# A causal attention stage on eight cores: the mask of the second scores moves from TensorE to VectorE, and copies change engines

### What does this kernel compute?

```python
q, k = gelu(rope(linear(x, wqr, bqr))), gelu(rope(linear(x, wkr, bkr)))   # split into 16 heads of 8
v = linear(gelu(linear(x, wkv, bkv)), wv, bv)
s = einsum('bqhd,bkhd->bhqk', q, k) * 8 ** -0.5
s = where(tril, s, -inf)
out = linear(einsum('bhqk,bkhd->bqhd', softmax(s), v), wo, bo)
```

### What does the change do?

The masking matmuls of the turned rounds are gone. DVE instead multiplies the diagonal blocks of each exponentiated round, in place and cut off above at 3.0e38, by a 0/1 tile (`shown`, two copies of `lowT`, in the first `probT` buffer). For that the two strips of the middle round change places, so that the diagonal blocks lie side by side. Weighted products wait for this product instead of the exponential. The first three turned rounds come one step earlier, and the last pairs' weighted products come one step after the turned round instead of two. Stacks 1 to 7 are all copied by ACT, and stack 3 is made after the first scores. The results (`wide_out`) of the last two groups are copied by DVE instead of ACT.

```diff
+        TURNED_STRIPS = [[(3, 0)], [(0, 0), (2, P)], [(1, 0)]]
...
+        def turned_step(r):
+            return r + LAG - 1 if r < 3 else r + LAG
+
+        TURNED_AT = {turned_step(r): r for r in range(ROUNDS)}
...
         def weighted_step(m):
 
-            return 3 * (2 * (m // 3) + 1) + m % 3 + LAG + WEIGHTED_LAG
+            return turned_step(3 * (2 * (m // 3) + 1) + m % 3) + (WEIGHTED_LAG if m // 3 < PAIRS // 2 - 1 else 1)
...
+        shown = probT[0][:, 0:2 * P]
...
+        def l1a_cut_own(eng, r):
+            n, x = r // 3, r % 3
+            tiles = len(STRIPS[x])
+            own = l1a_exp(n, x)[:, :, 0:P * tiles]
+            if r == 0:
+                eng.wait_ge(sig("l1a_constants"), L1A_CONSTANTS + 1)
+            eng.wait_ge(sig("self_exp"), r + 1)
+            eng.scalar_tensor_tensor(own, own, 3.0e38, shown[:, 0:P * tiles].unsqueeze(1).broadcast_to([P, 2, P * tiles]),
+                                     ALU.min, ALU.mult).then_inc(sig("l1a_own_cut"), 1)
...
         def stack_copier(n):
-            return "act" if n % 2 else "dve"
+            return "act" if n else "dve"
...
-            for n in range(4):
+            for n in range(3):
                 l1a_stack_pe(pe, n)
...
+                if step == 0:
+                    l1a_stack_pe(pe, 3)
                 if 1 <= step <= 3:
-                    pe.wait_ge(sig("l1a_stacked_act"), 2)
+                    pe.wait_ge(sig("l1a_stacked_act"), 3)
                     keep_clock_up(pe, 1, 7)
-                if 0 <= step - LAG < ROUNDS:
-                    l1a_turned_pe(pe, step - LAG)
+                if step in TURNED_AT:
+                    l1a_turned_pe(pe, TURNED_AT[step])
...
         def l1a_turned_pe(pe, r):
...
-            for b in range(2):
-                own = banks[:, b, :].rearrange("p (t q) -> p t q", t=NT)[:, 0:3 * len(strips) - 2:3]
-                nc.tensor.matmul(own, hidden16[:, :], ident16[:, :].unsqueeze(1).broadcast_to([P, len(strips), P]),
-                                 start=False, stop=False, skip_group_check=True)
...
         def l1a_weighted_pe(pe, m):
...
-            pe.wait_ge(sig("self_exp"), 3 * (2 * g + 1) + x + 1)
-            for i, at in STRIPS[x]:
+            pe.wait_ge(sig("l1a_own_cut"), 3 * (2 * g + 1) + x + 1)
+            for i, at in TURNED_STRIPS[x]:
...
         def l1a_act(act):
...
-            for n in (1, 3):
+            for n in (1, 2, 3):
                 l1a_stack_keep(act, act_copy, n)
...
                 for n in batches_at(step):
...
+                    if L1A_BATCHES[n][0] < 2:
+                        l1a_result_keep(act, act_copy, n)
...
         def l1a_dve(dve):
...
-            for n in (0, 2):
-                l1a_stack_keep(dve, nc.vector.tensor_copy, n)
+            l1a_stack_keep(dve, nc.vector.tensor_copy, 0)
...
+                if step - 1 in TURNED_AT:
+                    l1a_cut_own(dve, TURNED_AT[step - 1])
+                for n in batches_at(step):
+                    if L1A_BATCHES[n][0] >= 2:
+                        l1a_result_keep(dve, nc.vector.tensor_copy, n)
```

More of the change, by code:

```diff
@@ L1198, in round_len @@
             return sum(l1a_len(n) for n, _ in STRIPS[r % 3])
+        def turned_step(r):
+            return r + LAG - 1 if r < 3 else r + LAG
+        TURNED_AT = {turned_step(r): r for r in range(ROUNDS)}
         L1A_ORDER = []
-        for r in range(ROUNDS + LAG):
-            L1A_ORDER += [("max", r)] if r < ROUNDS else []
-            L1A_ORDER += [("turned", r - LAG)] if r >= LAG else []
+        for step in range(ROUNDS + LAG):
+            L1A_ORDER += [("max", step)] if step < ROUNDS else []
+            L1A_ORDER += [("turned", TURNED_AT[step])] if step in TURNED_AT else []
         def round_banks(kind, r):
@@ L1429, in l1a_pe @@
                     n = STACK_STEPS[step]
-                    pe.wait_ge(sig("l1a_stacked_" + stack_copier(n - 1 if n > 4 else 2)), (n + 1) // 2 if n > 4 else 2)
+                    pe.wait_ge(sig("l1a_stacked_act"), n - 1 if n > 4 else 2)
                     l1a_stack_pe(pe, n)
@@ L1460, in l1a_scores_pe @@
             if n < BY_SELECT:
-                pe.wait_ge(sig("l1a_stacked_dve"), n + 1)
-                pe.wait_ge(sig("l1a_stacked_act"), n + 1)
+                pe.wait_ge(sig("l1a_stacked_dve"), 1)
+                pe.wait_ge(sig("l1a_stacked_act"), 2 * n + 1)
             else:
@@ L1480, in l1a_turned_pe @@
             round_free_pe(pe, "turned", r)
-            banks, strips = round_banks("turned", r), STRIPS[r % 3]
+            banks, strips = round_banks("turned", r), TURNED_STRIPS[r % 3]
             for i, at in strips:
@@ L1516, in l1a_weighted_pe @@
                 pe.wait_ge(sig("self_v_kept"), 1)
-                pe.wait_ge(sig("l1a_stacked_act"), BY_SELECT)
-                pe.wait_ge(sig("l1a_stacked_dve"), BY_SELECT)
+                pe.wait_ge(sig("l1a_stacked_act"), 2 * BY_SELECT - 1)
             if x == 0 and g:
@@ L1558, in l1a_joined_act, with l1a_result_keep @@
             nc.scalar.activation(joined[:, 0, st.col:st.col + W], st.var, ACT.Copy).then_inc(sig("self_joined"), 1)
+        def l1a_result_keep(eng, copy, n):
+            g, tiles, weighted = L1A_BATCHES[n]
+            cols = slice(P * tiles[0], P * tiles[-1] + P)
+            eng.wait_ge(sig("self_weighted"), weighted)
+            if g >= 2:
+                eng.wait_ge(sig("l1a_by_token"), g - 1)
+            copy(wide_out[:, g % 2, cols], bank[7 if n == PAIRS // 2 - 1 else 6][:, cols]).then_inc(sig("l1a_slots_kept"), 1)
         def l1a_act(act):
             l1a_prep_act(act)
-            for n in (1, 3):
+            for n in (1, 2, 3):
                 l1a_stack_keep(act, act_copy, n)
             for step in range(weighted_step(3 * PAIRS // 2 - 1) + 1):
-                if step in STACK_STEPS and STACK_STEPS[step] % 2:
+                if step in STACK_STEPS:
                     l1a_stack_keep(act, act_copy, STACK_STEPS[step])
@@ L1572, in l1a_act @@
                     nc.scalar.activation(max_rows(n)[0:PARTS_AT, :], bank[7][0:PARTS_AT, :], ACT.Copy).then_inc(sig("l1a_max_kept"), 1)
-                r = step - LAG
-                if 0 <= r < ROUNDS:
+                if step in TURNED_AT:
+                    r = TURNED_AT[step]
                     n, x = r // 3, r % 3
@@ L1594, in l1a_dve @@
             l1a_values_dve(dve)
-            for n in (0, 2):
-                l1a_stack_keep(dve, nc.vector.tensor_copy, n)
+            l1a_stack_keep(dve, nc.vector.tensor_copy, 0)
             for step in range(weighted_step(3 * PAIRS // 2 - 1) + 3):
-                if step in STACK_STEPS and STACK_STEPS[step] % 2 == 0:
-                    l1a_stack_keep(dve, nc.vector.tensor_copy, STACK_STEPS[step])
                 if step < ROUNDS:
@@ L1631, in l1a_pool @@
             pool.wait_ge(sig("l1a_constants"), L1A_CONSTANTS)
-            for n in range(PAIRS):
-                l1a_max_parts_pool(pool, n)
+            nc.gpsimd.tensor_copy(shown.rearrange("p (t q) -> p t q", t=2), w("lowT").unsqueeze(1).broadcast_to([P, 2, P]))                .then_inc(sig("l1a_constants"), 1)
+            for step in range(3, ROUNDS + LAG + 1):
+                if step % 3 == 0 and step <= ROUNDS:
+                    l1a_max_parts_pool(pool, step // 3 - 1)
         def l1a_max_parts_pool(pool, n):
```

### Where does the old version spend its time?

How to read it: one execution, slowest core, us unless ns; L and a number is a source line. 1 busy time by engine, 2 the same in 40 slices (tenths; PEclk the granted TensorE clock), 3 DMA queues, 4 the chain that set the end, 5 groups by cost and what they waited for, 6 DMA issues and landing times.

```text
span 321.2 us, 4673 instructions; the slowest of 8 cores (317.1 to 321.2 us)
## 1 busy us (share of the span) xinstructions
PE 289.6 (90%) x1759; PEld 173.1 (54%) x1759; DVE 161.4 (50%) x344; ACT 153.4 (48%) x292; POOL 63.3 (20%) x113
## 2 busy tenths in 40 slices
PE   6798999999997888999999899988988899898987
PEld 2456987745535433343435578833453465456785
DVE  0555655175677478655621297157342217522452
ACT  1524654457543481655555455446752455423422
POOL 1600065932669911212110000000000000000000
PEclk9879999999999999999999999999999999999899
DMA  6997000000000014000000370000000000000000
GB/s 147 306 336 277 2 2 2 1 0 2 0 0 0 1 35 123 25 2 3 0 2 2 117 299 2 1 0 2 1 0 2 0 0 2 0 2 0 0 3 8
DMA packets 3222, 13.71 MB, mean 43 GB/s; under 512 B 768, under 2 KB 1280, under 8 KB 2816
## 3 DMA queue, kind: packets, MB, share of 16 engines
q1 hardware_dynamic: 3200, 13.42, 12.9%
HBM read 12.96 MB, written 0.46 MB: 42 GB/s over the span
## 4 chain that ended last, share of the span: by engine, by line
PE 58%; DVE 17%; ACT 10%; issue 7%; POOL 3%; DMA 3%; SPq 1%; DVEq 0%; ACTq 0%; POOLq 0%
PE psum L850 5%; PE psum L218 4%; PE psum L786 4%; PE psum L1029 3%; DMA w_sb<-in_weights 3%; POOL big L1152 3%; PE psum L1529 3%; PE psum L230 3%; PE psum L799 2%; PE psum L1485 2%; PE psum L1495 2%; DVE negmax L1606 2%; PE psum L2262 2%; ACT squares L243 2%; PE psum L829 2%
## 5 line engine op out<-in xcount | busy, mean ns | idle before, releaser
L218 PE MATMUL psum<-ident 128*128 128x512 bf16 x190 | 51.2, 384 | 0.0
L1606 DVE TENSOR_REDUCE negmax<-psum 128x2 f32<-128x1024 f32 (+3 forms) x32 | 25.3, 820 | 15.9 <-PE psum L1474 15.9
L1029 PE MATMUL psum<-x_pad,w_sb 128*128 128x512 f32 x64 | 29.3, 598 | 0.5 <-DVE big L1101 0.5
L218 PEld LDWEIGHTS psum<-ident 128*128 128x128 bf16 x190 | 18.6, 100 | 16.2 <-issue 2.0
L850 PE MATMUL psum<-vals,probT 128*128 128x27 f32 (+7 forms) x148 | 20.4, 276 | 0.0
L896 DVE TENSOR_REDUCE smax<-psum 128x4 f32<-128x308 f32 x28 | 13.2, 473 | 14.3 <-PE psum L786 14.3
L786 PE MATMUL psum<-kheads,qT 128*128 128x308 f32 (+1 forms) x72 | 19.1, 384 | 0.4
L850 PEld LDWEIGHTS psum<-vals,probT 128*128 128x128 f32 (+1 forms) x148 | 18.4, 191 | 1.9 <-issue 1.8
L1029 PEld LDWEIGHTS psum<-x_pad,w_sb 128*128 128x128 f32 x64 | 11.4, 190 | 13.2 <-issue 8.6
L1152 POOL TENSOR_TENSOR big<-big 128x512 f32<-128x512 f32 x10 | 14.4, 1455 | 17.8 <-DVE big L1128 17.8
L868 ACT ACTIVATE probT<-psum 128x640 f32<-128x640 f32 (+1 forms) x18 | 10.9, 608 | 14.5 <-PE psum L799 14.4
(11 more groups left out here) (385 smaller groups left out, 567.4 us busy)
## 6 DMA issues: line engine op xcount, KB each, us to landing
w_sb<-in_weights SPq DMA_DIRECT2D x1, 3264.0 KB, 12.4
w_sb<-in_weights SPq DMA_DIRECT2D x1, 2048.0 KB, 17.7
w_sb<-in_weights SPq DMA_DIRECT2D x1, 1104.0 KB, 21.1
w_sb<-in_weights SPq DMA_DIRECT2D x1, 896.0 KB, 10.2
w_sb<-in_weights SPq DMA_DIRECT2D x1, 832.0 KB, 22.9
w_sb<-in_weights SPq DMA_DIRECT2D x1, 720.0 KB, 23.9
w_sb<-in_weights SPq DMA_DIRECT2D x1, 704.0 KB, 12.2
ints_sb<-in_ints SPq DMA_DIRECT2D x1, 512.0 KB, 12.3
```

What stands on the lines that cost most here:

```text
L218: nc.tensor.matmul(bank[b].rearrange("p (n c) -> p n c", n=4), ident16[:, :], ident16[:, :].unsqueeze(1).broadcast_to([P, 4, P]), start=Tr ...
L1029: nc.tensor.matmul(bank[n], w("l0f_w1", 512 * e + P * blk, 512 * e + P * blk + P), x_all, start=True, stop=True)\
L1606: ins = nc.vector.tensor_reduce(negmax2[n % 2][:, i, :], round_banks("max", step)[:, :, at:at + l1a_len(i)], X, ALU.max, negate=True)
```

### What were the times without the change?

| | |
|---|---|
| runs of the kernel | 322.79 us median of 3 (322.15 to 340.15) |
| profiled execution | 322.97 us, span of its slowest core 321.2 us |
| spans of the 8 cores | 317.1 to 321.2 us, granted clock 0.984 to 0.995 |
| busy over the span | PE 90%, DVE 50%, ACT 48%, POOL 20% |
| chain of waits, whole span | PE 58%, DVE 17%, ACT 10%, issue 7% |
| rounds of the stage | first max scores at 119.85 us, last weighted product ends at 172.7 us |
| granted clock, 138 to 202 us | 1.00 in each 4 us stretch |
| DVE copy of a stack (L1349, 4 of them) | 683 ns mean |
| first reductions | start 120.49 and 122.23 us, a stack copy at 121.64 between them |
| first POOL maxima split | starts at 124.25 us, PE turns them at 125.40 us after 1.38 us idle |
| chain at 165.59 to 167.70 us | 0.58 and 0.30 issue, then ACT wide_out L1586 0.58, ACT expd L1572 0.48 |
| exponential, 1024 / 512 elements a row | 1025 / 598 ns mean |

### What was expected?

PE was taken to bound the stage between about 125 and 173 us; gains of 2.3 (weighted stretches), 0.3 (unweighted), 1.8 (start-up) and 0.3 us (end), about 4.6 in total, gave 318.2 us, range 316.2 to 320.9.

### Faster or slower?

The edit cost 3.2% of the run time.

The change makes the kernel slower: 333.39 us median of 4 runs (331.55 to 345.18) against 322.9 us. The ratio is 1.0323, with a 95% interval of 1.0205 to 1.0441. In each of the six executions on record the slowest core is one whose TensorE clock was lower for part of the time, while the cores that kept their clock are faster than before. In single executions of several of these kernels, of the one before too, two to eight cores are in a slower state, with a mean clock mostly under 0.92 and up to 349 us (345.18 us is one); core records under 0.92 are not counted as low cores further down.

What follows compares the result with a forecast made beforehand.

Steps and rivals of the forecast that it cites:

- its way to the slower side: Changed stage: VectorE delays reductions and PE's banks, each three rounds lose about 0.4 us, total 325 us; no separate chance given.
- What the mask matmuls are worth: 24 turned rounds: removing two mask matmuls from each frees 6.1 us of PE time, though not all comes back.
- the three rounds with weighted products: Steady rounds: PE time falls from 7.01 to 6.25 us per three; three such stretches give 2.3 us.
- the three without: Steady rounds without weighted products: PE needs 4.3 us, VectorE leads, 4.9 us expected against 5.04; two stretches give 0.3 us.
- What DVE's products cost: 24 masking products on VectorE: 0.42 us for 256 elements a row, 0.69 for 512, 1.5 us per three rounds.
- The start-up: Steps 0 to 9: two VectorE stack copies of 0.68 us leave and mask products go, gaining about 1.8 us.
- The end: Last rounds, paced by ScalarE's exponentials: slot copy of 0.6 us saved, about 0.3 us paid, 0.3 us net gain.
- the longer way exponential, product, weighted matmul: Last rounds: the extra hop through the product before the weighted matmul costs about 0.3 us.

### Why was the prediction wrong?

The prediction was 318.2 us, 316.2 to 320.9, with a chance of 0.02 for slower by over 2%. The time is 333.39 us, 3.2% slower.

**The main cause, and the step that failed.** The prediction added up PE's time at full clock throughout. It put a change of the clock at nothing, without a reason, and its way to the slower side (325 us) came from DVE holding up every three rounds. In fact three waits of PE, of 0.40, 0.23 and 0.44 us at 130 to 132 us, let the granted clock fall from 2.4 to 1.2 GHz on all eight cores. Six recovered within about 4 us, two only after 24 us of unbroken PE work, and a second fall followed on three cores in the end of the stage. A core with a mean clock of 0.93 to 0.95 takes 327 to 333 us, a core that keeps its clock 316.8; five of the six executions had one to four such slow cores, and the sixth is the one of 345.18 us. With 11 matmuls of 0.22 us that compute nothing needed put into the idle time, and all else as in the change, no core fell in the stage in the profiled execution and the kernel took 320.33 us, 0.9935 of before (0.9906 to 0.9963). That is 13 us less than without them. With only the four at 130 to 132 us it took 323.13. The other way round, two DVE products put into the kernel before, with all its mask matmuls kept, gave PE one more wait of 0.47 us; one of eight cores fell, and the kernel went from 321.79 to 326.04 us while cores that kept their clock stayed at 318.7.

The Trainium skill, page "TensorE: Matmul & The Clock Gate", section "A second HAM failure mode: psum-queue depth-cycling", describes a kernel in which "the PE micro-idles between MM groups frequently enough" that the clock moves between its two levels. The trace agrees on the falls (1.00 to 0.50 behind two waits for PSUM rooms, 0.40 and 0.23 us, and one of 0.44 us for POOL's parts of the maxima).

**What the mask matmuls are worth.** The prediction said 6.1 us, all on the path, 0.76 us in each three rounds. Taken out alone, in the kernel before, they gave 4.2 us on cores that kept their clock (318.6 to 314.4) and 318.09 us for the kernel. The 0.76 us was right in the three rounds with weighted products (7.01 to 6.25 us). It was too large in the three without, which went from 5.04 to 4.69 us and not to the 4.3 that the prediction named, and in the start-up and the end, which gave 0.9 and 0.6 us. What holds the rounds without weighted products at 4.69 us is not shown.

**What DVE's products cost.** The durations were right: 0.42 and 0.68 us measured. Three rounds with weighted products were forecast at 6.25 us and took 6.25. Three without were forecast at 4.9 us and took 4.93, but partly by luck: the forecast was 4.3 us of PE work held up to 4.9 by DVE, and without the products, with all else as in the change, the three rounds still took 4.69 us. So the products cost 0.24 us there and not 0.6. Taking all of them out gave 2.1 us on cores that kept their clock: about 0.3 in the start-up, 0.5 in the two stretches without weighted products, and 1.4 in the end.

**The start-up.** Forecast: 1.8 us gained by moving two stack copies off DVE and by the missing masks. Measured on a core at full clock, from the projections (L1360, L1380 after) to the third turning of the maxima: 23.13 us before (109.59 to 132.72), 22.56 after (109.57 to 132.13), so 0.57. The first turning came only 0.1 us sooner: PE's idle ahead of it shrank from 1.39 to 0.88 us, but the maxima, not the copies, still set it. The mask matmuls alone, taken out of the kernel before, gave 0.9 us here; with the change, part of that went into the very waits that cost the clock.

**The end.** Forecast: 0.3 us gained. Measured: 0.9 us lost (9.23 us before, 10.15 after). The prediction charged 0.3 us for the longer way exponential, product, weighted matmul; with one step of distance instead of two PE waited 1.02 and 0.88 us for it, and without the products the same stretch took 8.79 us.

On a core that keeps its clock the terms add up to 0.57 + 3 x 0.76 + 2 x 0.1 - 0.9 = 2.1 us in the stage, near the 1.8 us between the medians, instead of the 4.6 forecast.

**What stays open.** Why two cores stay at half clock for 24 us and six do not, with the same instructions and the same waits, no run here tells. Nor is it told whether what counts is the idle or how little work PE has around it: in the kernel before each core has one wait of 1.38 or 1.39 us and, 7.7 us behind it, one of 0.30, and none fell. How the loss divides between the products and the moved rounds is open too: without the products 324.64 us, with the rounds moved back 330.52 us, both medians of four executions, and in both some cores fell.

### What carries over to other kernels?

When PE is full at full clock and a change takes work from it, look for the places where it will now wait, and price a cluster of short waits as a possible fall of the clock on one of the cores and not at its length. Here 1.07 us of waits cost about 10 us of the slowest core's time. Read the spans and clocks of all cores first: eight equal programs with spans of 316.5 to 329.8 us and clocks to match say at once that no engine's work explains the difference. Filling the idle with matmuls that compute nothing needed both tests such a theory and took away the whole loss here (320.33 us, against 321.79 for the kernel before).

### What did the runs show of the hardware?

- After a fall, PE work alone did not bring the clock back at once on every core. Core 5 was busy for the whole of 140 to 150 us at 0.50 and came back at about 156 us; core 4 was back by 140 us with the same instructions.
- Few and short waits are enough: one of 0.47 us, 2.9 us behind one of 0.30 us, let one of eight cores fall; two of 0.40 and 0.41 us two of eight; three (0.40, 0.23, 0.44 us) all eight. In the kernel before one of 1.38 us, with one of 0.30 us 7.7 us behind it, let none fall. The cores of one kernel had the same waits, whether they fell or not.
- A DVE product of two SBUF operands held up a POOL operation on SBUF: a POOL subtraction of 8 elements, else 0.21 us, took 0.63 us and ended 0.07 us behind DVE's product of 0.69 us. The Trainium skill, page "SBUF — State Buffer", section "SBUF: two separate sides", says that a DVE operation with two SBUF inputs and a GpSimd operation that reads SBUF take a shared pair of ports as an exclusive lock; the trace agrees. In the kernel after, the first of POOL's four operations on the maxima went from 0.22 to 0.31 us in the mean. PE also gained a wait of 0.37 us for POOL in each of the two later stretches without weighted products; the longer operation can be only a part of it.
